# Routed attention block: the value sums leave the transpose bank for a bank of the first score round

### Which function is being tuned?

```
x = L0_attn_x; xn = layernorm(x)
q, k, v = xn @ wq, xn @ wk, xn @ wv        # 16 query heads, 4 key/value heads, D = 64
tk_vals, tk_idx = top_k(xn @ wr, 2)        # of 4 nodes, per head
tk_w = softmax(tk_vals)
member[..., n] = n in tk_idx;  pos = cumsum(member) - member
for n in range(4):
    qr, kr = rope(q, pos[..., n]), rope(k, pos[..., n])
    scores = qr @ kr.T * D**-0.5, or -1e9 where not (causal and member[key, n])
    outs[n] = softmax(scores) @ v
y = sum over the token's 2 nodes of tk_w * outs[node]
out = x + y @ wo + ffn(xn)                 # ffn: Win, relu(s * W1 + b1) . W2, Wout
```

### Which lines change?

Value sums are written to the first bank of the set that now holds part 0 of every pair (`p_sum`); parts 1 and 2 share the other set (`p_alt`). The bank `p_pt` is left to transposes. On TensorE the score rounds stand at the head of each step, parts 0 and 1 together in the even step, and the value sum runs one step later (5 instead of 4). On ScalarE the first exponentials of a step come first, then the copies of scores; the copies of transposes and of value sums come at the end. In `exps` the two calls change places.

```diff
+VALUES_OF = 5
-        p_s = [... nc.psum_tensor(name, [128, 2, 512], fp32) for name in ("p_even", "p_odd")]
+        p_sum, p_alt = (... nc.psum_tensor(name, [128, 2, 512], fp32) for name in ("p_sum", "p_alt"))
 TensorE, scores:
-                wait(pe, scores_merged, 3 * H + part - 1)
-                bank = p_s[(hp + part) % 2]
+                wait(pe, scores_merged, 3 * H + (-2, 0, 2)[part])
+                if part == 0:
+                    wait(pe, yT_made, H - 3)
+                bank = (p_sum, p_alt, p_alt)[part]
 TensorE, transpose_probs:
-                wait(pe, yT_made, b * HP + g // 2)
 TensorE, mix_values (into p_sum[..., 0, at] instead of p_pt[..., at]):
+                pe.wait_ge(scores_merged, merged)
 TensorE, steps:
-                    lb, g, there = lagged(b, k, TURN_OVER)
-                    if k < NH and k % 2 == 0:
-                        scores(b, k // 2, 0)
+                    if k < NH:
+                        for part in (0, 1) if k % 2 == 0 else (2,):
+                            scores(b, k // 2, part)
+                    lb, g, there = lagged(b, k, TURN_OVER)
                     if there:
                         transpose_probs(lb, g)
-                    if k < NH:
-                        scores(b, k // 2, 1 + k % 2)
...
-                    if there and k % 2 == 1:
-                        mix_values(lb, g // 2, par if k >= TURN_OVER else 1 - par)
                     if k < NH and k % 2 == 0:
                         for rb, hp in rotated(b, k, more):
                             project_q(rb, hp, par if k < NH - 4 else 1 - par)
+                    lb, g, there = lagged(b, k, VALUES_OF)
+                    if there and g % 2 == 1:
+                        mix_values(lb, g // 2, ..., 3 * (b * HP + k // 2) + 1 if k < NH else 3 * B * HP)
 ScalarE, steps:
-                    if there and k % 2 == 1:
-                        keep_probsT(lb, g)
-                    if k < NH and k % 2 == 0:
-                        keep_later(b, k // 2, 0)
-                    (keep_yT, lag TURN_OVER + 1)
+                    if exponent:
+                        exps(xb, xg, 0)
+                    if k < NH:
+                        for part in (0, 1) if k % 2 == 0 else (2,):
+                            keep_later(b, k // 2, part)
                     (codes, positions, whole, values, outT, xT, logits)
-                    if there:
-                        exps(lb, g, 0)
-                    if k < NH:
-                        keep_later(b, k // 2, 1 + k % 2)
-                    if there:
-                        exps(lb, g, 1)
-                    if there and k % 2 == 0:
-                        keep_probsT(lb, g)
+                    if exponent:
+                        exps(xb, xg, 1)
+                    if there:
+                        keep_probsT(lb, g)
+                    if there and g % 2 == 1:
+                        keep_yT(lb, g // 2, par if k >= VALUES_OF + 1 else 1 - par)
```

More of the change, by code:

```diff
@@ L150, in pb @@
             return ctx.enter_context(nc.psum_tensor(name, [128, 512], fp32))
-        p_s = [ctx.enter_context(nc.psum_tensor(name, [128, 2, 512], fp32)) for name in ("p_even", "p_odd")]
+        p_sum, p_alt = (ctx.enter_context(nc.psum_tensor(name, [128, 2, 512], fp32)) for name in ("p_sum", "p_alt"))
         p_exp, p_qk, p_misc, p_pt = (pb(n) for n in ("p_exp", "p_qk", "p_misc", "p_pt"))
@@ L442, in transpose_probs, with mix_values @@
                 last.then_inc(pt_mm, 1)
-            def mix_values(b, hp, par):
+            def mix_values(b, hp, par, merged):
                 H, vs = b * HP + hp, slice(D * (hp // 2), D * (hp // 2) + D)
@@ L449, in mix_values @@
                 wait(pe, yT_made, H)
+                pe.wait_ge(scores_merged, merged)
                 for blk, at, cols in ((0, slice(0, 256), slice(0, 256)), (1, slice(128, 256), slice(256, 384))):
                     for h in range(2):
-                        last = mm(p_pt[64 * h:64 * h + 64, at], v_sb[:, par, blk, vs], probsT[:, (2 * hp + h) % 4, cols],
+                        last = mm(p_sum[64 * h:64 * h + 64, 0, at], v_sb[:, par, blk, vs], probsT[:, (2 * hp + h) % 4, cols],
                                   start=(blk == 0), stop=(blk == 1))
@@ L495, in steps @@
             def steps(b, par, more, more2):
-                for k in range(NH + (0 if more else TURN_OVER)):
+                for k in range(NH + (0 if more else VALUES_OF)):
+                    if k < NH:
+                        for part in (0, 1) if k % 2 == 0 else (2,):
+                            scores(b, k // 2, part)
                     lb, g, there = lagged(b, k, TURN_OVER)
-                    if k < NH and k % 2 == 0:
-                        scores(b, k // 2, 0)
                     if there:
                         transpose_probs(lb, g)
-                    if k < NH:
-                        scores(b, k // 2, 1 + k % 2)
                     if k < NH and k % 4 == 3:
@@ L514, in steps @@
                             project_q(rb, hp, par if k < NH - 4 else 1 - par)
+                    lb, g, there = lagged(b, k, VALUES_OF)
+                    if there and g % 2 == 1:
+                        mix_values(lb, g // 2, par if k >= VALUES_OF else 1 - par, 3 * (b * HP + k // 2) + 1 if k < NH else 3 * B * HP)
                     if more and k == 1:
@@ L614, in keep_later @@
                 wait(act, scores_merged, C - 1)
-                fn(later[:, (hp + part) % 2].rearrange("p (h j) -> p h j", h=2), p_s[(hp + part) % 2][:, :, 256:512], ACT.Copy).then_inc(later_kept, 1)
+                fn(later[:, (hp + part) % 2].rearrange("p (h j) -> p h j", h=2), (p_sum, p_alt, p_alt)[part][:, :, 256:512], ACT.Copy).then_inc(later_kept, 1)
             def exps(b, g, s):
@@ L629, in exps @@
                 near, far = 1024 + 256 * h + 128 * s, 512 * s + 256 * h
+                fn(to[:, 128:384], merged[:, m, far:far + 256], ACT.Exp,
+                   bias=neg_max[:, m, 2 * s + h:2 * s + h + 1], accum_out=total[:, r, 2 + s:3 + s])
                 fn(to[:, 0:128], merged[:, m, near:near + 128], ACT.Exp,
-                   bias=neg_max[:, m, 4 + 2 * h + s:5 + 2 * h + s], accum_out=total[:, r, s:s + 1])
-                fn(to[:, 128:384], merged[:, m, far:far + 256], ACT.Exp,
-                   bias=neg_max[:, m, 2 * s + h:2 * s + h + 1], accum_out=total[:, r, 2 + s:3 + s]).then_inc((exp0_made, exp1_made)[s], 1)
+                   bias=neg_max[:, m, 4 + 2 * h + s:5 + 2 * h + s], accum_out=total[:, r, s:s + 1]).then_inc((exp0_made, exp1_made)[s], 1)
             def keep_probsT(b, g):
@@ L649, in keep_yT @@
                     wait(act, out_mm, b - 1)
-                fn(yT[:, par, hp], p_pt[:, 0:256], ACT.Copy).then_inc(yT_made, 1)
+                fn(yT[:, par, hp], p_sum[:, 0, 0:256], ACT.Copy).then_inc(yT_made, 1)
             def keep_outT(b):
@@ L676, in steps @@
             def steps(b, par, more, more2):
-                for k in range(NH + (0 if more else TURN_OVER + 1)):
+                for k in range(NH + (0 if more else VALUES_OF + 1)):
                     if more and k == 4:
                         slot_exps(b + 1)
-                    lb, g, there = lagged(b, k, TURN_OVER)
-                    if there and k % 2 == 1:
-                        keep_probsT(lb, g)
-                    if k < NH and k % 2 == 0:
-                        keep_later(b, k // 2, 0)
-                    lb, g, there = lagged(b, k, TURN_OVER + 1)
-                    if there and g % 2 == 1:
-                        keep_yT(lb, g // 2, par if k >= TURN_OVER + 1 else 1 - par)
+                    xb, xg, exponent = lagged(b, k, EXP)
+                    if exponent:
[3 more added lines that the diff above has]
+                            keep_later(b, k // 2, part)
                     if more:
@@ L702, in steps @@
                         keep_logits(b + 2, par)
-                    lb, g, there = lagged(b, k, EXP)
+                    if exponent:
+                        exps(xb, xg, 1)
+                    lb, g, there = lagged(b, k, TURN_OVER)
                     if there:
-                        exps(lb, g, 0)
-                    if k < NH:
-                        keep_later(b, k // 2, 1 + k % 2)
-                    if there:
-                        exps(lb, g, 1)
-                    lb, g, there = lagged(b, k, TURN_OVER)
-                    if there and k % 2 == 0:
                         keep_probsT(lb, g)
+                    lb, g, there = lagged(b, k, VALUES_OF + 1)
+                    if there and g % 2 == 1:
+                        keep_yT(lb, g // 2, par if k >= VALUES_OF + 1 else 1 - par)
                     if k < NH and k % 4 == 3:
@@ L846, in merge @@
                 both = lambda t: t.rearrange("p (h j) -> p h j", h=2)
-                tt(both(merged[:, m, 512 * part:512 * part + 512]), p_s[(hp + part) % 2][:, :, 0:256], both(later[:, (hp + part) % 2]),
```

(1 more changed line is left out.)

### Where does the old version spend its time?

The page is one execution under the profiler, slowest core; times in us unless marked ns, Lnnn a source line. Parts: engine busy times, 40 slices in busy tenths (PEclk is TensorE's granted clock), DMA queues, the critical chain, the costliest instruction groups (busy, mean ns, idle before and its releaser), DMA issues.

```text
span 3446.4 us, 60067 instructions
## 1 busy us (share of the span) xinstructions
PE 2509.5 (73%) x13410; PEld 1376.7 (40%) x13410; DVE 2127.8 (62%) x5443; ACT 2243.1 (65%) x6755; POOL 2083.4 (60%) x2315
## 2 busy tenths in 40 slices
PE   2777777777777777777777777777777777777777
PEld 1344343434434334444334433444343343434444
DVE  4666665666656666556666566665666665666665
ACT  2666666676666666666666666666666666666675
POOL 2666665666656666556666566665666655666664
PEclk9888888888888888889889898888889888888898
DMA  3221212122111222112122112221111212122120
GB/s 103 48 45 43 50 46 47 39 49 49 45 44 39 52 48 50 44 42 46 44 50 51 43 39 50 50 47 44 44 45 46 50 44 48 41 47 52 44 52 17
DMA packets 85092, 162.00 MB, mean 47 GB/s; under 512 B 21456, under 2 KB 47568, under 8 KB 84656
## 3 DMA queue, kind: packets, MB, share of 16 engines
q1 hardware_dynamic: 84656, 157.30, 19.7%
HBM read 14.61 MB, written 4.19 MB: 5 GB/s over the span
## 4 chain that ended last, share of the span: by engine, by line
PE 56%; ACT 16%; issue 14%; DVE 9%; ACTq 1%; DVEq 0%; POOL 0%; POOLq 0%
PE p_odd L432 13%; PE p_even L432 12%; PE p_pt L441 8%; PE p_misc L463 7%; DVE neg_max L855 5%; PE p_qk L401 5%; PE p_qk L402 3%; ACT later L615 3%; ACT yT L650 3%; PE p_pt L452 3%; ACT exp L632 2%; ACT exp L630 1%; ACT cs L601 1%; ACT cs L602 1%; PE p_misc L390 1%
## 5 line engine op out<-in xcount | busy, mean ns | idle before, releaser
L1042 POOL TENSOR_SCALAR scaled<-exp,recip,wslot 128x128 f32<-128x128 f32 (+1 forms) x1024 | 516.5, 514 | 666.3 <-DVE recip L863 666.3
L441 PE MATMUL p_pt<-cst,probs 128*128 128x128 f32 x1536 | 313.1, 321 | 540.3 <-ACT yT L650 423.3
L1014 POOL TENSOR_TENSOR prod_k<-k_sb,pair_cs 128x1024 f32<-128x1024 f32 x256 | 602.2, 2352 | 70.4 <-DMA pair_cs<-cs 35.2
L1032 POOL TENSOR_SCALAR_AFFINE_SELECT merged<-merged 128x512 f32<-128x512 f32 x512 | 326.2, 637 | 415.0 <-DVE merged L847 412.1
L847 DVE TENSOR_TENSOR merged<-p_odd,later 128x512 f32<-128x512 f32 x384 | 265.0, 690 | 469.8 <-ACT later L615 469.8
L441 PEld LDWEIGHTS p_pt<-cst,probs 128*128 128x128 f32 x1536 | 193.5, 161 | 841.9 <-issue 736.2
L855 DVE TENSOR_REDUCE neg_max<-merged 128x4 f32<-128x1024 f32 (+1 forms) x512 | 481.2, 941 | 37.7 <-issue 37.7
L847 DVE TENSOR_TENSOR merged<-p_even,later 128x512 f32<-128x512 f32 x384 | 264.3, 688 | 378.3 <-ACT later L615 378.1
L615 ACT ACTIVATE later<-p_even 128x512 f32<-128x512 f32 x384 | 227.4, 592 | 412.6 <-PE p_even L432 412.6
L432 PE MATMUL p_even<-rot 64*128 64x256 f32 (+1 forms) x2048 | 490.7, 568 | 0.0
L432 PE MATMUL p_odd<-rot 64*128 64x512 f32 (+1 forms) x2048 | 485.8, 563 | 0.0
(11 more groups left out here) (139 smaller groups left out, 4752.0 us busy)
## 6 DMA issues: line engine op xcount, KB each, us to landing
pair_cs<-cs SPq DMA_DIRECT2D x1024, 128.0 KB, 2.3
code_pair<-code SPq DMA_DIRECT2D x512, 8.0 KB
x_ln<-in_L_attn_x_dram SPq DMA_DIRECT2D x32, 128.0 KB, 2.1
x_out<-in_L_attn_x_dram SPq DMA_DIRECT2D x32, 128.0 KB, 2.1
out_dram<-x_out SPq DMA_DIRECT2D x32, 128.0 KB, 1.9
wq_sb<-in_L_attn_wq_dram SPq DMA_DIRECT2D x1, 512.0 KB, 8.1
wo_sb<-in_L_attn_wo_dram SPq DMA_DIRECT2D x1, 512.0 KB, 5.7
pair_cs<-shape_constants SPq DMA_DIRECT2D x1, 384.0 KB, 3.4
```

Source lines behind the costliest of these rows:

```text
L441: last = nc.tensor.transpose(p_pt[:, 128 * j:128 * j + 128], probs[:, g % 2, 128 * j:128 * j + 128], ident)
L1014: tt(prod_k[:, :, :].rearrange("p c (s i) -> p c s i", s=2), k_sb[:, kv % 2].rearrange("p c (o i) -> p c o i", o=1).broadcast_to([128, 2, ...
L1032: nc.gpsimd.affine_select(out=at, in_=at, pattern=[[0, 4], [-1, 128]], compare_op=ALU.is_ge, fill=low_fill, base=0, channel_multiplier=1). ...
L1042: ts(scaled[:, r, cols], exp0[:, r, cols], recip0[:, r, n:n + 1], wslot[:, par, n, g, 0:1], ALU.mult, ALU.mult).then_inc(scaled_made, 1)
```

### What were the times without the change?

| what | before |
|---|---|
| median of 3 runs | 3446.2 us (3445.79 to 3447.39) |
| profiled execution | 3448.15 us, span 3446.4 us |
| TensorE (PE) busy | 2509.5 us, 73% |
| ScalarE (ACT) busy | 2243.1 us, 65% |
| VectorE (DVE) busy | 2127.8 us, 62% |
| GpSimd (POOL) busy | 2083.4 us, 60% |
| mean granted TensorE clock | 0.869 of full |
| chain that ended last | PE 56%, ACT 16%, issue 14%, DVE 9% |

### Did it help?

Change in run time: -8.3%.

The changed kernel takes 3162.62 us (3153.3 to 3171.63, 4 runs) against 3446.8 us before: a ratio of 0.9175, 95% interval 0.9145 to 0.9206, or 284.2 us less. The profiled execution took 3153.3 us with a span of 3151.5 us.

The account below looks back on a forecast made before the run. No single engine was taken as the bound (TensorE busy 73%), but hand-overs between engines. Quiet pairs 0.3 us, sine pair 3 us, four loaded about 0.3 us each: 4.5 us times 32, 144 us less, so 3302 us, between 3190 and 3450.

Parts of the forecast that it names:

- the wait on the shared bank: Even-step transposes wait until ScalarE has copied the previous value sum from their bank: TensorE idle 423.3 us over 256 head pairs.
- the gap moves to the first score round: After the change the value sum's copy ends ScalarE's odd step, and the next pair's first scores wait for it.
- a quiet pair: Pair with a 9.12 us period; ScalarE's work of about 8.8 us lets it fall only to about 9.0, gaining 0.1 us.
- the sine pair: Pair where ScalarE makes the sine table; first score rounds and transposes run beside it, returning 3 us of a 4.51 us wait.
- four other loaded pairs: The four loaded pairs of a batch element's eight, besides three quiet ones and the sine pair: about 0.3 us gain each.
- the whole sum of 144 us: Total predicted gain: 4.5 us per batch element times 32, a third of the 423.3 us transpose wait.
- The way to a slower kernel: Third round waits for the second's merge, behind exponentials put first on ScalarE: 0.4 us per pair, about 3550 us; slower 0.20.

### Why the gain was twice what was predicted

**Main cause.** Before, ScalarE's copy of the value sum stood between the first score round and the transposes, which shared its bank; the second round stood behind the transposes. So each pair ran in series: first round, copies on ScalarE, transposes, second round, copy. The changed banks take the copy out of that series. With the banks changed and both orders of before kept, the kernel took 3207.87 us, 240.0 us less than before; with one wait put back in that kernel at the old place (transposes after the copy of the first round) it took 3551.62 us, 343.7 us more, although it kept all else of the new banks. With the banks changed, both orders of before kept, the value sum in its old step and its copy at the end of ScalarE's odd step, it took 3169.92 us, which is the changed kernel's time within its scatter. The Trainium skill, page "Perfetto Trace Analysis", section "Matmuls", advises that independent matmul groups rotate through different PSUM banks, so that one group's copy-out overlaps the next group's matmuls; the trace agrees, as the 423.3 us that the transposes waited for ScalarE's copy of the value sum are gone, and 6.9 us of waiting for copies of earlier transposes are left.

**That the wait on the shared bank is what the change takes out:** right, by the runs with the banks alone (3207.87 us) and with the wait put back (3551.62 us).

**That the gap moves to the first score round:** right. The first round waits 145.9 us for the value sum's copy.

**That a quiet pair can gain only 0.1 us, because ScalarE's work of about 8.8 us fills it:** the number came out, but by luck. The three quiet pairs of a batch element, those with the routing beside them, take 32.11 us together where they took 32.13; one by one they do change (11.16, 9.34 and 11.63 us before, 9.99, 12.19 and 9.93 us after). The reason does not hold. In the kernel before, the 9.12 us from 1557.52 to 1566.64 hold just the work that was added up, and ScalarE was busy for 6.42 us of them:

```profile
core 0: us, PE busy (x) PEld busy (x) DVE busy (x) ACT busy (x) POOL busy (x), PEclk, DMA share, GB/s
1557.52:1566.64 9.12, 6.64 (x45) 3.43 (x46) 8.65 (x29) 6.42 (x22) 7.86 (x9) 1.00 0.23 52
```

VectorE was busy for 8.65 us there. What keeps the quiet pairs at their length was not tried, and stays open.

**That the sine pair gives 3 us:** too much. The two pairs around the sine table take 28.77 us together where they took 30.61, 1.84 us less. TensorE does get two rounds done beside the table, but then waits 4.85 us for the first round's merge, ahead of the value sum that uses the same bank. With the banks alone the two pairs take 26.44 us (mean over 14 elements), 4.2 us less than before, so 3 us were there to be had.

**That four other loaded pairs give about 0.3 us each:** this is the step that failed. A loaded pair has angle tables, the output projection or the next layer norm beside it. Without the pair next to the sine table, which is counted above, three of them give 2.62, 2.43 and 2.22 us, 7.27 us together where 1.2 was forecast for all four. With the sine table's 1.84 that is 9.11 us for a batch element, and 284.2 us over 32 elements is 8.9. The mechanism was named, but the 0.3 us stood without a row to size it, and the whole sum of 144 us was set beside the idle time ahead of the transposes, as a third of its 423.3 us. That row counts only the idle time of one engine. The wait delayed all that stood behind it in TensorE's order: the second round, its copy, its merge and the third round. Two kernels show that the place decides: with 448.7 us of waiting ahead of the transposes, between the first round and the second, the kernel took 3551.62 us; with 270.1 us ahead of other transposes, behind the second round, it took 3169.92 us. That the delay became part of a loaded pair's length because ScalarE waits there for scores is argued, not tried; it fits that over the span ScalarE's score copies waited 766.4 us for TensorE before (412.6 and 353.8 for the two sets) and 524.8 us after (416.8 and 108.0). Which pair gives how much also hangs on the rest of the order: with the banks alone the pair of steps 4 to 6 takes 15.42 us, no less than before, while the pairs around the sine table give 4.2 us.

**What the forecast left out is the clock.** TensorE's busy time fell by 131.0 us with the same matmuls, and the mean granted clock rose from 0.869 to 0.899. By the traces, from the first record of the clock on, TensorE was busy for 741.6 us at half the clock before and for 585.8 us after, and for 1756.6 and 1771.1 us at the full clock. A row that shows it: the second matmuls of the query projection, which take 379 ns at the full clock and 634 ns at half, took 451 ns in the mean before and 381 ns after. The Trainium skill, page "TensorE: Matmul & The Clock Gate", section "What's actually happening", has two levels, 1.2 GHz and 2.4 GHz; the trace agrees, as the granted clock in both traces is either full or half. Before, the projection came after a second round which had followed a gap; after, it follows two rounds and the transposes without one. The 155.8 us less at half clock are worth some 60 to 80 us (an estimate, from 634 to 379 ns and from the clock's factor of two); the rest of the 131.0 us is not explained by the clock and stays open. Nor does the clock order the times: with TensorE's old order in the changed kernel the mean was 0.911 in the profiled execution and the time 3277.19 us, and with ScalarE's old order 0.897 and 3504.94 us, against 0.899 and 3162.62 us. The clock was not tried apart from the wait.

**The way to a slower kernel, that the third round waits for the second's merge and that exponentials delay this:** did not come about in the changed kernel, where the third round waits 18.7 us on that merge. It is near, though. With ScalarE's old order under TensorE's new one, the kernel took 3504.94 us, slower than before: ScalarE then waits 559.7 us for transposes that stand behind the third round, and the copies of scores come late. With TensorE's old order under ScalarE's new one it took 3277.19 us. So with the new banks the two orders are worth a gain only together, and on top of the banks alone they give 45 us (3207.87 to 3162.62).

**What stays open:** the exchange of the two exponentials was part of every kernel with the new banks and was not tried alone; as the kernel with the wait put back had it too, it does not make the gain by itself. ScalarE's new order was not tried with the old banks. Why the new banks with a wait at the old place are 103.5 us slower than the kernel before is not shown. That is 3.2 us for a batch element, and 2.0 us stand in the pair of steps 6 to 8, which takes 15.65 us (mean over 13 elements) where it took 13.61; the shared set of the second and third round and the value sum in the even step are both candidates.

### What carries over to other kernels?

A wait row gives the idle time of one engine, not what the wait costs: look at what stands behind it in that engine's order, and whether another engine waits for that. When two results share a bank and one is emptied between two rounds of the main loop, move one of them out of it, so that nothing between those rounds waits for its copy, and look for another place for that copy; here the order of the rest could stay (3169.92 us against 3162.62). When orders on two engines are changed together, try each alone: here, with the new banks, either without the other was slower than neither (3504.94 and 3277.19 us against 3207.87).

### What did the runs show of the hardware?

Runs of the changed kernel scatter more than those of the kernel before: 3153.3 to 3171.63 us (0.58%) against 3445.79 to 3447.93 us (0.06%), with mean granted clocks of 0.899 to 0.889 that fall as the time rises. No run here shows why.

The second matmuls of the query projection took 379 ns at the full granted clock and 634 ns at half of it, a factor of 1.67 and not of two.
